# A two-layer transformer on one core: SyncE's DMA order, the set-up and the seam between the layers rearranged

### Which function is being tuned?

```python
# layer 0
mod = silu(c) @ w_adaln + b_adaln
h = modulate(ln(x), sh_msa, sc_msa)
q, k, v = split(h @ w_qkv + b_qkv)
attn = softmax(einsum('bhqd,bhkd->bhqk', q, k) * hd ** -0.5)
x = x + g_msa * (einsum('bhqk,bhkd->bhqd', attn, v) @ w_proj + b_proj)
xf = modulate(ln(x), sh_mlp, sc_mlp)
cw = weights of the top 2 of 4 experts, softmax of xf @ w_gate
moe = sum_e cw[e] * (gelu(xf @ w1[e] + b1[e]) @ w2[e] + b2[e])
x = x + g_mlp * moe
# layer 1: the same with a weighted LayerNorm, wq/wk/wv/wo, and one MLP fc1, gelu, fc2
```

### Which lines change?

Stores of t = 1, 2 are split in two: STORE writes the quarter of the group's first sequence (96 KB) and STORE_R the other three (288 KB), on a semaphore of its own. The first LOAD of a group waits for the small stores and the quarters, the second for the rests. In attention steps STORE and STORE_R come at the end of the step in which the part is made, one step earlier than before.

`store_gates` no longer waits; the first G_ATT load waits for the store instead. Of the late weights, those of w1, the gate and fc1 are loaded in the set-up, ahead of the gates' store; w2, b2, fc2 and the LayerNorm's vectors, four DMAs a step, in steps 23 to 30 of layer 0's attention; wq, wk, wv in group 0 of its MLP. None are loaded in steps 0 to 22.

In the set-up, STATS and MOMENTS of group 1 come ahead of the weights' splitting, its H_MAIN, H_REST and all of its QK ahead of the first scores and of most loads; other PSUM banks make that possible. LOAD 3 follows in step -2.

In `product` the order of the four matmuls changes: hhi twice, then hlo, then hR, with a wait ahead of each for the first product of a group. At the seam, STATS and MOMENTS of MLP group 3 go from behind UP tiles 14 and 15 to tiles 7 and 8, ahead of MIX, and APPLY from behind tiles 16 and 17 to DOWN blocks 1 and 2. In layer 1's MLP H_MAIN goes from behind UP tile 3 to tile 1, H_REST from tile 4 to tile 3.

```diff
+        REST_BANK = {0: bank[3], 1: bank[1]}
...
+        MODT_BANK = ((bank[1], bank[2]), (bank[2], bank[0]))
         QK_BANK = ((PREP, bank[1], bank[2]), (PREP, bank[4], bank[5]), (PREP,) * 3, (PREP,) * 3,
                    (PREP, bank[1], bank[2]), (PREP, bank[2], bank[3]), (PREP,) * 3, (PREP,) * 3)
-        V_BANK = ((PREP, bank[3]),) + ((PREP, PREP),) * 3
+        V_BANK = ((bank[3], SMALL),) + ((PREP, PREP),) * 3 + ((PREP, bank[3]),) + ((PREP, PREP),) * 3
         DOWN_BANK = bank[4], bank[5], SMALL
 
...
                     r = p - GP * i
-                    q = r + 1 if L == 0 and i == 1 else r
+                    early = L == 0 and i == 1
+                    q = 0 if early else r
...
                             first.append(("APPLY", (n, (2, 3))))
-                    if -10 <= q <= -8:
-                        first.append(("STORE", (a, q + 10)))
                     if -11 <= q <= -9:
                         pre.append(("PART_R", (a, q + 11)))
                         mid.append(("PART_B", (a, q + 11)))
+                        late.append(("STORE", (a, q + 11)))
+                        if q > -11:
+                            late.append(("STORE_R", (a, q + 11)))
+                    if early and p < -2:
+                        late.append(("V", (a, p + 4)))
+                    if early and p == -2:
+                        late += [("STORE", (a, 2)), ("STORE_R", (a, 2)), ("LOAD", 3)]
+                    if early and p == -1:
+                        first.append(("APPLY", (2, (2, 3))))
                     if r == -15:
                         late.append(("H_MAIN", n))
...
                     late.append(("GATES", 1))
-                if p >= 0:
-                    late.append(("LATE", None))
+                if 23 <= p < 31:
+                    late.append(("LATE", 4))
                 if 9 <= p < 19:
                     mid.append(("ROUND_W", p - 9))
...
                 return
-            yield "MOMENTS", 1
+            yield "APPLY", (1, (0, 1))
             yield "QK", (0, 0)
             yield "QK", (0, 1)
             yield "PART_R", (0, 0)
             yield "PART_B", (0, 0)
             yield "STORE", (0, 0)
+            yield "APPLY", (1, (2, 3))
             yield "QK", (0, 2)
             yield "PART_R", (0, 1)
...
             yield "STORE", (0, 2)
-            yield "APPLY", (1, range(G))
+            yield "STORE_R", (0, 1)
+            yield "STORE_R", (0, 2)
+            yield "MODT", (0, 1)
             yield "V", (0, 0)
             yield "V", (0, 1)
-            yield "MODT", (0, 1)
+            yield "STATS", 2
+            yield "MOMENTS", 2
+            yield "H_MAIN", 1
+            yield "SPLIT_M", 1
+            yield "H_REST", 1
+            yield "SPLIT_R", 1
+            yield "APPLY", (2, (0, 1))
             yield "MOD", (1, 0)
             yield "MOD", (1, 1)
-            yield "H_MAIN", 1
-            yield "STATS", 2
-            yield "H_REST", 1
-            yield "MOMENTS", 2
-            yield "H_SPLIT", 1
-            for B in range(G):
-                yield "LOAD", B
+            yield "LOAD", 0
             yield "QK", (1, 0)
-            yield "APPLY", (2, range(G))
+            yield "PART_R", (1, 0)
+            yield "PART_B", (1, 0)
+            yield "LOAD", 1
+            yield "STORE", (1, 0)
+            yield "QK", (1, 1)
+            yield "PART_R", (1, 1)
+            yield "PART_B", (1, 1)
+            yield "QK", (1, 2)
+            yield "PART_R", (1, 2)
+            yield "PART_B", (1, 2)
+            yield "STORE", (1, 1)
+            yield "STORE_R", (1, 1)
+            yield "LOAD", 2
 
         def mlp_order(L, g):
...
                 if L == 0 and g == 1 and m == 11:
                     yield "WEIGHTS", 1
-                if more and m == (10 if L == 0 else 3):
+                if more and m == (10 if L == 0 else 1):
                     yield "H_MAIN", n + 1
-                if more and m == (13 if L == 0 else 4):
+                if more and m == (13 if L == 0 else 3):
                     yield "H_REST", n + 1
-                if L == 0 and g == NG - 2 and m >= 14:
-                    yield (("STATS", n + 2), ("MOMENTS", n + 2), ("APPLY", (n + 2, (0, 1))),
-                           ("APPLY", (n + 2, (2, 3))))[m - 14]
+                if L == 0 and g == 0 and m < 8:
+                    yield "LATE", 2
+                if L == 0 and g == NG - 2 and m in (7, 8):
+                    yield ("STATS", "MOMENTS")[m - 7], n + 2
                 if to_attention and m in (0, 2):
                     yield from (("LOAD", G * a + j) for j in (2 * (m // 2), 2 * (m // 2) + 1))
...
                            + [("PART_R", (a, 0)), ("PART_B", (a, 0)), ("STORE", (a, 0))],
-                           1: [("PART_R", (a, 1)), ("PART_B", (a, 1)), ("STORE", (a, 1)),
-                               ("PART_R", (a, 2)), ("PART_B", (a, 2)), ("STORE", (a, 2)),
-                               ("V", (a, 0)), ("V", (a, 1))],
+                           1: [("PART_R", (a, 1)), ("PART_B", (a, 1)), ("STORE", (a, 1)), ("STORE_R", (a, 1)),
+                               ("PART_R", (a, 2)), ("PART_B", (a, 2)), ("STORE", (a, 2)), ("STORE_R", (a, 2)),
+                               ("V", (a, 0)), ("V", (a, 1)), ("APPLY", (n + 2, (0, 1)))],
+                           2: [("APPLY", (n + 2, (2, 3)))],
                            3: [("H_MAIN", n + 2)],
                            4: [("H_REST", n + 2)],
...
             need(sp, "pooled", 4)
+            sp.dma_start(sg[:, :], w_gate[0:CM, :]).then_inc(s["ld_w1"], 16)
+            sp.dma_start(sf, fc1_w[0:CM, :]).then_inc(s["ld_f1"], 16)
+            need(sp, "rest_zero", 1)
+            b1f = b1.rearrange("e h -> (e h)").unsqueeze(0)
+            for k in range(NS):
+                a = SLOT * k
+                sp.dma_start(s1r[a:a + CR, :].rearrange("p (e h) -> p e h", e=EXPERTS),
+                             w1_c[CM:C]).then_inc(s["ld_w1"], 16)
+                sp.dma_start(s1r[a + CR:a + CR + 1, :], b1f).then_inc(s["ld_w1"], 16)
+                sp.dma_start(sgr[a:a + CR, :], w_gate[CM:C, :]).then_inc(s["ld_w1"], 16)
+                sp.dma_start(sfr[a:a + CR, :], fc1_w[CM:C, :]).then_inc(s["ld_f1"], 16)
+                sp.dma_start(sfr[a + CR:a + CR + 1, :], fc1_b.unsqueeze(0)).then_inc(s["ld_f1"], 16)
             half = P // 2
-            for e in range(EXPERTS):
...
+                for i, v in enumerate((ln1_w, ln1_b, ln2_w, ln2_b)):
+                    m, odd = MT1 * i, i % 2
+                    sp.dma_start(w2_sb[:, m + odd:m + odd + 4, :],
+                                 w2[i, odd * half:odd * half + 4 * P, :].rearrange("(m p) c -> p m c", p=P)
+                                 ).then_inc(s["ld_w2"], 16)
                     yield
...
+                sp.dma_start(b2_sb[:, :, :], b2.partition_broadcast(P)).then_inc(s["ld_w2"], 16)
+                yield
...
                 for i, w in enumerate((wq, wk, wv)):
                     sp.dma_start(sq[1][:, i * C:(i + 1) * C], w[0:CM, :]).then_inc(s["ld_qkv1"], 16)
...
                 sp.wait_ge(s["part_c"], 3 * a + t + 1)
-                for which, lo, n, row in (((t - 1, 0, ROWS8, 0),) if t > 0 else
-                                          ((0, 0, HEADS, ROWS8), (1, HEADS, HEADS, ROWS8))):
-                    sp.dma_start(qk_dram[a, which, :, :, row:row + n, :].rearrange("j p c t -> c (j p) t"),
-                                 parts[lo:lo + n, t, :, :, :].rearrange("c j p t -> c (j p) t")
-                                 ).then_inc(s["scr_w"], 16)
+                if t > 0:
+                    sp.dma_start(qk_dram[a, t - 1, 0, :, 0:ROWS8, :].rearrange("p c t -> c p t"),
+                                 parts[0:ROWS8, t, 0, :, :]).then_inc(s["scr_w"], 16)
+                    return
+                for which in range(2):
+                    sp.dma_start(qk_dram[a, which, :, :, ROWS8:CT, :].rearrange("j p c t -> c (j p) t"),
+                                 parts[which * HEADS:(which + 1) * HEADS, t, :, :, :]
+                                 .rearrange("c j p t -> c (j p) t")).then_inc(s["scr_w"], 16)
+
+            def store_rest(a, t):
+
+                sp.wait_ge(s["part_c"], 3 * a + t + 1)
+                sp.dma_start(qk_dram[a, t - 1, 1:, :, 0:ROWS8, :].rearrange("j p c t -> c (j p) t"),
+                             parts[0:ROWS8, t, 1:, :, :].rearrange("c j p t -> c (j p) t")
+                             ).then_inc(s["scr_rest"], 16)
 
             def load_qk(B):
...
                     need(sp, "scr_w", 64 * (a + 1))
+                if j == 1:
+                    need(sp, "scr_rest", 32 * (a + 1))
...
+                if a % NG == 0 and half == 0:
+                    sp.wait_ge(s["gate_st"], 16 * (L + 1))
...
                 sp.wait_ge(s["gate_c"], 2 * L + 2)
                 sp.dma_start(gate_dram[L].rearrange("w b c -> b w c"),
                              mod_sb[:, :, 2 * C:]).then_inc(s["gate_st"], 16)
```

(41 more changed lines are left out.)

80 lines of the change are left out of this document (31 added, 49 removed).

### Where does the old version spend its time?

One profiled execution on the slowest core, in us unless ns is written; L12 is line 12 of the kernel. 1 busy time (PEld: TensorE's weight loads), 2 busy tenths in 40 slices (PEclk: granted clock), 3 DMA queues, 4 the chain that ended last, 5 costly groups with the idle time before them and its releaser, 6 DMA issues.

```text
span 503.1 us, 10693 instructions
## 1 busy us (share of the span) xinstructions
PE 430.3 (86%) x4010; PEld 346.0 (69%) x4010; DVE 276.8 (55%) x787; ACT 275.8 (55%) x523; POOL 130.3 (26%) x216
## 2 busy tenths in 40 slices
PE   4847798696889999999994999998898969898996
PEld 1415567484666789879873997797686847677775
...
GB/s 218 250 135 190 162 106 157 134 108 135 131 88 41 1 1 1 25 0 1 23 1 1 29 44 155 81 0 71 138 144 137 137 150 135 51 27 1 49 48 70
DMA packets 51099, 42.50 MB, mean 84 GB/s; under 512 B 33287, under 2 KB 43454, under 8 KB 51044
## 3 DMA queue, kind: packets, MB, share of 16 engines
...
## 4 chain that ended last, share of the span: by engine, by line
PE 46%; SPq 22%; DMA 12%; DVE 8%; issue 5%; ACT 5%; POOL 2%; DVEq 0%; ACTq 0%; POOLq 0%
PE bank L1544 14%; SPq L622 7%; DMA qk_scratch<-parts 5%; PE bank L1562 3%; SPq L617 3%; DMA QA<-mT 3%; PE bank L1426 2%; DMA KA<-qk_scratch 2%; PE s_pair L1385 2%; PE st_pair L1407 2%; SPq L629 2%; PE st_pair L1335 2%; PE s_pair L1335 2%; PE s_pair L1337 2%; PE s_pair L1336 2%
## 5 line engine op out<-in xcount | busy, mean ns | idle before, releaser
L1142 DVE TENSOR_REDUCE mx<-s_pair 128x8 f32<-128x1024 f32 x64 | 78.1, 1220 | 47.5 <-PE s_pair L1385 46.9
L1544 PE MATMUL bank<-w_sb,hid 128*128 128x144 f32 x640 | 80.9, 287 | 0.9 <-DVE aT L1221 0.9
L1544 PEld LDWEIGHTS bank<-w_sb,hid 128*128 128x128 f32 x640 | 80.2, 191 | 2.0 <-DVE aT L1221 1.2
L870 ACT ACTIVATE pr<-st_pair 128x1024 f32<-128x1024 f32 x64 | 65.8, 1028 | 17.0 <-PE st_pair L1407 16.7
L919 ACT ACTIVATE hid<-s_pair 128x512 f32<-128x512 f32 x40 | 23.3, 612 | 51.5 <-PE s_pair L1338 51.4
L1385 PE MATMUL s_pair<-KA,QA 81*128 81x128 bf16 x416 | 36.1, 237 | 14.9 <-DMA KA<-qk_scratch 10.9
L1385 PEld LDWEIGHTS s_pair<-KA,QA 81*128 81x128 bf16 x416 | 28.3, 106 | 24.1 <-issue 17.5
L1426 PE MATMUL bank<-pr,V 128*10 128x128 f32 x1024 | 42.5, 286 | 0.0
L1407 PE MATMUL st_pair<-QA,KA 83*128 83x128 bf16 x416 | 35.2, 233 | 5.0 <-DMA QA<-mT 4.7
L758 POOL TENSOR_TENSOR bw<-b_sb,cw 128x576 f32<-128x576 f32 x16 | 19.9, 1244 | 73.1 <-DVE cw L1204 73.1
L743 POOL TENSOR_TENSOR xs<-xs,tmp 128x144 f32<-128x144 f32 x32 | 17.1, 533 | 82.1 <-DVE tmp L1163 52.5
...
## 6 DMA issues: line engine op xcount, KB each, us to landing
...
qk_scratch<-parts SPq DMA_DIRECT2D x16, 384.0 KB, 4.4
...
```

The costliest lines, as they stand in the source:

```text
L870: sc.activation(pr[:, Pn % 2, :], st_pair[:, :], ACT.Exp, scale=SCALE).then_inc(s["exp_s"], 1)
L1142: v.tensor_reduce(mx[:, HP * h:HP * (h + 1)], s_pair[:, :].rearrange("p (h k) -> p h k", k=SEQ), AX.X, ALU.max).then_inc(s["max_s"], 1)
L1544: last = te.matmul(dst, hid[:, at:at + SEQ], w2_sb[:, MT1 * e + i, :], start=(i == 0), stop=(i == MT1 - 1))
```

### How long did it take before?

| | |
|---|---|
| median of 3 runs | 502.41 us (501.9 to 504.55) |
| the profiled execution, device time | 504.89 us |
| its span | 503.1 us |
| mean granted TensorE clock | 0.935 |
| busy: TensorE, VectorE, ScalarE, GpSimd | 430.3, 276.8, 275.8, 130.3 us |
| DMA packets | 51099, 42.50 MB, 84 GB/s over the span |

### Did it help?

Change in run time: -4.7%.

The changed kernel takes 480.74 us (median of 4 runs, 478.74 to 486.74) where the kernel before takes 503.48 beside it: a ratio of 0.953, 95% interval 0.948 to 0.958, so 22.7 us gained. The forecast was 471; the time lies inside the range of 463 to 484, and 9.7 us of the forecast gain are missing.

What follows compares the result with a forecast made beforehand. The prediction took waits on SyncE's queue and transfers to bound the kernel, TensorE at 46%. Terms 5.6 + 16.4 + 7.0 + 8.4 - 5.4 = 32.0 gave 472.9 from the profile, 470.4 from the median, taken as 471; range 463 to 484.

Steps and rivals of the forecast that it cites:

- set-up: Before layer 0's attention: small stores and quarters let the first load and first exponential come sooner; 5.6 us gained.
- attention, layer 0: Layer 0's attention: without late weights and store waits it nears layer 1's length, 92.2 against 108.65; 16.4 us gained.
- seam: Between the layers: earlier statistics end the wait for GpSimd's power, so QK ends sooner without half clock; 8.4 us gained.
- attention, layer 1: Layer 1's attention: loads start 3 to 4 us sooner, ending two waits of scores for loads; 7.0 us gained.
- MLP, layer 1: Layer 1's MLP: earlier transposes wait for the last application, in two groups; 5.4 us lost.
- a sign against it: Attention: the forecast expected no gap over 2 us before the scores of steps 12 and 20.
- the old stall: Layer 1's attention: score at 415.26 waited 3.89 us for its load; 5.9 us put down to it and half clock.
- the gates' wait: SyncE in layer 0's attention: one wait of 5.3 us for the gate store, counted within the 16.4.
- Rival 1: DMA engines, not SyncE's issue, hold layer 0: it gains 8, layer 1 nothing, total 486 us; chance 0.12.
- The wait for rstd: Seam: applications wait 8.64 us for GpSimd's power; the forecast expected no such wait after the change.
- Rival 2: Layer 1's MLP loses nothing, a stall hidden in the GELU's chain pays it: 465 us; chance 0.09.
- Rival 3: Rests land so late that every group's second load is exposed, at six groups 38 us: 508 us; chance 0.02.

Runs made afterwards that it cites:

- MLP order back: Changed kernel with layer 1's MLP H_MAIN again behind UP tile 3 and H_REST behind tile 4: 473.51 us, ratio to before 0.943.
- three orders altered: Changed kernel with layer 1's MLP transposes back, the seam's APPLY all behind DOWN block 0, LOAD 2 ahead of group 1's stores in set-up: 471.78 us.
- stores a step later: Changed kernel with split stores kept but issued one step later in attention: 479.33 us, ratio to before 0.953.

### Where the forecast was right and where it was wrong

The change's terms, from all profiles in which a stage's code is the changed kernel's (before: 50.94; 108.65; 190.1 to 190.5; 97.39, 96.43, 96.72, mean 96.85; 55.7):

| step | forecast gain | found | from |
|---|---|---|---|
| set-up | 5.6 (3.5 to 7) | 4.1 (4.3) | first exponential 46.05 to 48.37 in 8 profiles, mean 46.8 |
| attention, layer 0 | 16.4 (11.3 to 18.5) | 13.0 (14.8) | 94.20, 93.93, 93.79, and 100.56 |
| seam | 8.4 (5.7 to 9.5) | 7.1 | 183.3 in 5 profiles |
| attention, layer 1 | 7.0 (3.5 to 7.3) | 2.6 (3.6) | 90.48 to 98.12 in 8 profiles, mean 94.25 |
| MLP, layer 1 | -5.4 (-3 to -8) | -5.8 (-5.3), -7.2 at worst | last exponential to the end: 59.8 to 62.9 in 8 profiles |
| sum | 32.0 | 21.0 (24.5) | measured 22.7 |

In brackets is what is found without the profiles of the two longest executions; like is then compared with like, since the kernel before has none so long above its median.

**The step that failed is layer 1's attention**, mis-sized by 3.4 to 4.4 us. Its mechanism holds: the wait at step 12 is gone or under 0.5 us, that at step 20 fell from 3.89 to 1.14, and no load of the layer waits for the rests. But in four of eight profiles the score of step 20 still waits over 2 us, which the forecast had as a sign against it. It set the three steps around the old stall against 8.0 us, where the two best profiles take 9.2 and 8.6. And two things were taken too small. The quarter lands in 3.2 us in the median, and 3.90 at that place (store issued at 380.11, load at 384.07), not 2.6; and the transfer behind it takes 3.8 to 5.4 more. What is left of the wait is then paid again in the clock. With a gap of 0.60 us (MLP order back, step 20) the two exponentials behind it take 3.5 and 2.1 us, and the granted clock stays at 1.00; with 2.05 (three orders altered) they take 5.8 and 3.9, and the clock is at the lower level for nearly 7 us. These are the scores of the two, each with the busy times of the stretches around it:

```profile
384.58 0.61 PE L1434 MATMUL s_pair<-KA,QA 81*128 81x128 bf16 x8 [0.60 <-DMA KA<-qk_scratch]
...
382.00:388.00 6.00, 5.02 (x83) 4.00 (x79) 4.17 (x10) 3.42 (x6) 0.90 (x3) 1.00 0.62 168
```

```profile
382.95 1.01 PE L1434 MATMUL s_pair<-KA,QA 81*128 81x128 bf16 x8 [2.05 <-DMA KA<-qk_scratch]
...
380.00:386.00 6.00, 3.57 (x31) 3.00 (x31) 1.60 (x3) 1.80 (x4) 0.42 (x2) 0.73 0.55 166
386.00:392.00 6.00, 5.87 (x75) 4.71 (x75) 4.47 (x16) 2.47 (x5) 1.60 (x4) 0.70 0.38 125
```

1.45 us of gap cost 4.1. The size of the gap alone does not settle it: behind 1.37 us in the kernel before (387.58) the clock stayed at 1.00, behind 1.14 in the changed kernel (391.07) it was 0.50 for a little over 3 us, and behind 3.32 (stores a step later) for as long. The forecast counted a best case, in which no such gap is followed by the lower clock; two of eight profiles reach it (90.48 and 91.36), the other six have a late load at step 20 (two exponentials in 9.4 to 10.5 us instead of 5.6), at the fifth sequence, or at both. The new stall at the fifth load is of the same kind: in the kernel before that load waited 1.2 us for its stores; now it goes out at once, with the rest store and the gate loads issued in the 3 us ahead of it, and lands in 7.1 us in the profiled execution. That these transfers are what delays it is argued from the order and not shown. Why in some executions only stays open.

**Set-up**, 1.3 to 1.5 us too much. The first load was issued at 28.05 to 29.25 in eight profiles, 28.6 in the mean (the forecast has 28.8, though its terms, 25.7 + 2.6, add up to 28.3). Scores came at 34.3 to 36.95 (35). What was mis-sized is the way from there to the first exponential: 11.1 to 12.3 us, not 10.3. The turn of 2.2 us is 2.35: QK of group 1 is done by 31.9, TensorE stands 2.0 to 5.1 us idle, and nearly all of the five scores run at the lower clock, where in the kernel before QK had them at full clock from the third on. In six of the eight profiles the fifth score also waits 1.5 to 2.5 us for its load, and from that score to the exponential it is 2.0 us, not 1.5. The Trainium skill, DMA: Bandwidth & Descriptors, in the section on the anatomy of a DMA, has a fit for GpSimd's path by which a quarter would land in 2.2 us, 0.7 ahead of a whole store, as an estimate; the medians here are 3.2 and 4.4. For the first load the quarter took 2.5 us in one profile (issued at 25.58, load at 28.12), near it, and 3.6 in another (25.68, 29.25). The forecast says that by this fit the set-up would gain 1.5 us less; as the start before is measured, a quarter that lands in 2.2 instead of 2.6 would gain 0.4 more.

**Layer 0**, 1.6 to 3.4 us too much, and as near as that by luck, since its parts are wrong. The late weights are 9.8 us (moved alone), the gates' wait 2.3 and not 5.3, the split 2.8, each measured in another kernel. The forecast took the whole from a comparison with layer 1 and did not need to divide it; where it did, in the rivals, it took a wait of 5.3 us for 5.3 us of time. (Its dearest issue near, 0.78 us, leaves out the 0.90 in the same rows.) Issue on SyncE costs time, as forecast, but the sizes more: 46 DMAs of 16 bytes cost 3.6, heavier ones 11.0. Rival 1 is half right in its mechanism and wrong in its time.

**Seam**, 1.3 too much. The wait for rstd, the gap and the half clock went as told: QK ends 6.66 us after the last UP tile (255.21 - 248.55), 14.44 before, 7.8 gained there where 7.9 was forecast. The application counted at nothing, under shorter DOWN blocks, cost 1.05: VectorE's pieces there took 1.23 and 1.14 beside GpSimd's, and TensorE waited 0.87. Put behind block 0 it costs nothing.

**Layer 1's MLP**, right, within 0.4 us in the mean. Group 2's wait ends 4.29 us after UP's start (4.27 forecast), and DOWN comes 10.5 to 10.7 after UP where up to 9.8 was forecast. The rest is the clock again: behind the gap two tiles and the second transposes took 3.4 us in group 2 and 3.7 in group 1 instead of 2.35. Rival 2 falls.

**Rival 3** does not show: only the set-up's second load waits for the rests, up to 0.7 us in the eight profiles, and no later load of the changed kernel does.
